# Splitting the softmax reciprocal's release and moving the normalisation stages later in an attention loop

**Trace summary.** How to read it: one execution, slowest core, us unless ns; L and a number is a source line. 1 busy time by engine, 2 the same in 40 slices (tenths; PEclk the granted TensorE clock), 3 DMA queues, 4 the chain that set the end, 5 groups by cost and what they waited for, 6 DMA issues and landing times.

```text
span 4309.3 us, 42401 instructions; the slowest of 8 cores (4290.3 to 4309.3 us)
## 1 busy us (share of the span) xinstructions
PE 2757.7 (64%) x10880; PEld 949.3 (22%) x10880; DVE 2087.7 (48%) x3211; ACT 2440.6 (57%) x2878; POOL 671.6 (16%) x1234
## 2 busy tenths in 40 slices
PE   0597666575651796666675743466666676767686
PEld 0241111111110341111111111122222222323232
DVE  2113333332333023333333334878786868777795
ACT  1227557464641327465564624867676867676783
POOL 1010000000000000000000022333332323333340
PEclk9998889888875899788888876787878787878798
DMA  5120010101022110000101037434353434434451
GB/s 105 40 30 2 4 41 3 41 3 41 3 52 72 36 20 3 25 19 4 41 3 41 3 73 114 60 61 81 59 84 65 73 69 69 74 64 76 61 85 48
DMA packets 202281, 199.21 MB, mean 46 GB/s; under 512 B 23488, under 2 KB 166848, under 8 KB 202048
## 3 DMA queue, kind: packets, MB, share of 16 engines
q0 software_dynamic: 169792, 95.82, 17.4%
q1 hardware_dynamic: 32256, 100.68, 7.0%
HBM read 249.13 MB, written 33.55 MB: 66 GB/s over the span
## 4 chain that ended last, share of the span: by engine, by line
PE 28%; DVE 19%; DVEq 17%; ACT 14%; issue 8%; DMA 7%; ACTq 6%; POOL 1%; SPq 0%; POOLq 0%
ACT PTb L507 8%; PE pAT L521 6%; PE pA L323 5%; DMA xstream<-x 5%; DVE rbsb L400 5%; DVEq L402 5%; PE pA L494 5%; PE pBT L523 4%; DVEq L900 3%; PE pA L955 3%; DVEq L845 3%; DVE ft L869 3%; DVE fki L901 3%; PE pA L357 3%; ACTq L858 2%
## 5 line engine op out<-in xcount | busy, mean ns | idle before, releaser
L507 ACT ACTIVATE PTb<-pA,negB 128x1024 bf16<-128x1024 f32 x1024 | 1108.5, 1113 | 717.2 <-PE pA L497 704.5
L817 PE MATMUL pA<-xn,w1s 128*128 128x512 bf16 x2048 | 634.5, 471 | 474.2 <-ACT ft L832 455.5
L680 POOL DMA_DIRECT2D w1s<-w x1024 | 560.9, 582 | 1070.6 <-PE pA L817 1044.8
L521 PE MATMUL pAT<-PTb,vtm 128*65 128x512 bf16 x1024 | 446.1, 436 | 250.8 <-ACT PTb L507 163.6
L955 PE MATMUL pA<-w2b,gbuf 128*128 128x512 bf16 x2048 | 481.4, 396 | 93.4 <-ACT gbuf L923 93.4
L494 PE MATMUL pA<-qfm,kfm 64*128 64x512 bf16 x1024 | 432.0, 432 | 61.5 <-DVEq L595 59.1
L523 PE MATMUL pBT<-PTb,vtm 128*65 128x512 bf16 x1024 | 443.2, 433 | 0.0
L497 PE MATMUL pA<-qfm,kfm 64*128 64x512 bf16 x1024 | 432.5, 432 | 0.0
L817 PEld LDWEIGHTS pA<-xn,w1s 128*128 128x128 bf16 x2048 | 220.0, 112 | 856.3 <-issue 718.1
L388 DVE COPY uAB<-pAT 65x512 f32<-65x512 f32 x64 | 43.9, 687 | 677.7 <-PE pBT L523 646.9
L466 POOL DMA_DIRECT2D attn<-stgB x64 | 33.5, 523 | 1925.6 <-PE pBT L523 865.6
(11 more groups left out here) (79 smaller groups left out, 3358.6 us busy)
## 6 DMA issues: line engine op xcount, KB each, us to landing
w1s<-w POOLq DMA_DIRECT2D x1024, 64.0 KB, 2.6
xstream<-x SPq DMA_DIRECT2D x64, 512.0 KB, 3.8
x1rd<-x1s SPq DMA_DIRECT2D x64, 512.0 KB, 4.6
x1s<-x1t SPq DMA_DIRECT2D x32, 512.0 KB, 3.0
out<-outt SPq DMA_DIRECT2D x64, 256.0 KB, 2.2
wstr<-wqkv POOLq DMA_DIRECT2D x96, 128.0 KB, 5.4
w2b<-w POOLq DMA_DIRECT2D x32, 256.0 KB, 25.6
attn<-stgB POOLq DMA_DIRECT2D x64, 64.0 KB, 1.9
```

The source lines that it names most:

```text
L507: sc.activation(PT[:, kt % 2, :], pA[:, off:off + 1024], AF.Exp, bias=negB[:, 0:1], scale=SCALE).then_inc(c_s.sem, 1)
L521: t.matmul(pAT[0:65, :], lhs[:, 2 * pr, :], PT[:, kt % 2, 0:512], start=(kt == 0), stop=(kt == NKT - 1), skip_group_check=True)
L680: gp.dma_start(out=w1s[:, sl, dc, :], in_=w1[dc * 128:(dc + 1) * 128, grp * 256:(grp + 1) * 256]).then_inc(c_lw[sl].sem, 16)
L817: ins = t.matmul(pA[:, hb * 512:(hb + 1) * 512], w1s[:, sl, dc, (hm % 2) * 128:(hm % 2 + 1) * 128], xn2[:, bi % 2, dc, :], start=(dc == 0) ...
```

**Timings so far.**

| what | value |
|---|---|
| time, median of 2 runs | 4393.59 us (4361.09 to 4426.1) |
| the profiled execution's own time | 4311.57 us |
| its span on the slowest core | 4309.3 us |
| TensorE matmul busy | 2757.7 us (64%) |
| ScalarE busy | 2440.6 us (57%) |
| VectorE busy | 2087.7 us (48%) |
| exponential, line 507 | x1024, 1113 ns each |
| reciprocals, lines 400 and 401 | x64 each, 3344 and 3285 ns each |
| broadcast matmul, line 413 | x128, 465 ns each |
| attention, scores and V matmuls | x1024 each, 432 to 436 ns each |
| granted TensorE clock, 0 to 380 us | 0.98 |
| granted TensorE clock, 805 to 1240 us (attention) | 0.84 |
| granted TensorE clock, 2100 us to the end | 0.80 |

**Reference program.**

```python
def _L0_attn_ref(x, w_qkv, b_qkv, w_proj, b_proj):
    qkv = x @ w_qkv + b_qkv
    ...
    attn = jnp.einsum('bhqd,bhkd->bhqk', q, k) * SCALE
    attn = jax.nn.softmax(attn, axis=-1)
    out = jnp.einsum('bhqk,bhkd->bhqd', attn, v)
    ...
    return out @ w_proj + b_proj
...
x = x + _L0_attn_ref(_layernorm(x, axis=-1), ...)
x = x + _L0_ffn_ref(_layernorm(x, axis=-1), ...)
```

**Change tried.** The two reciprocals of a pair signal VectorE's counter one by one, each through its own instruction, where before a drain and a separate instruction signalled once after both. Stage 0 (the broadcast of A) now waits for A's reciprocals alone, and stage 2 (the broadcast of B) for the later of B's reciprocals and A's multiply. In the key loop, the four stages move from tiles 4, 6, 8, 10 to tiles 8, 10, 12, 14.

```diff
                     with nc.allow_low_precision(reason="softmax denom recip as bf16 bcast operand"):
-                        v.reciprocal(rbsb[64:65, 0:512], uAB[64:65, 0, :])
-                        v.reciprocal(rbsb[64:65, 512:1024], uAB[64:65, 1, :])
-                    v.drain()
-                    v.engine_nop().then_inc(c_v.sem, 1)
+                        v.reciprocal(rbsb[64:65, 0:512],
+                                     uAB[64:65, 0, :]).then_inc(c_v.sem, 1)
                 p.on("vector", ev)
                 c_v.n += 1
-                return ucp, c_v.n
+                rvA = c_v.n
+
+                def ev(v):
+                    with nc.allow_low_precision(reason="softmax denom recip as bf16 bcast operand"):
+                        v.reciprocal(rbsb[64:65, 512:1024],
+                                     uAB[64:65, 1, :]).then_inc(c_v.sem, 1)
+                p.on("vector", ev)
+                c_v.n += 1
+                return ucp, (rvA, c_v.n)
...
                 if st == 0:
-                    att_guards["_bc0"] = emit_bc(pr, rval, 0)
+                    att_guards["_bc0"] = emit_bc(pr, rval[0], 0)
                 elif st == 1:
                     att_guards["_mul0"] = emit_mul(pr, att_guards["_bc0"], 0)
                 elif st == 2:
-                    att_guards["_bc1"] = emit_bc(pr, att_guards["_mul0"], 1)
+                    att_guards["_bc1"] = emit_bc(pr, max(rval[1], att_guards["_mul0"]), 1)
...
-                    tmarks = {4: 0, 6: 1, 8: 2, 10: 3}
+                    tmarks = {8: 0, 10: 1, 12: 2, 14: 3}
```

**Forecast.** Bound between head pairs by TensorE's wait at A's broadcast, not by TensorE or ScalarE. 314 us for inner pairs plus 8 us for block ends, less some 12 us: 310 us off 4393.59 us, predicting 4085 us, range 4010 to 4180 us.

**Outcome.** New time over old: 0.9395, so faster.

The changed kernel took 4091.5 us (median of 11 runs, 4053.43 to 4172.62), beside 4406.98 us for the kernel before (10 runs, 4309.69 to 4426.1). In some executions the cores of one die (cores 0 to 3 or 4 to 7), or of both, showed a lower granted clock and the time was some per cent longer; the medians take these in, while each ratio here is of the executions without them. The ratio is 0.9395, with a 95% interval from 0.9318 to 0.9472. The four quickest executions of the changed kernel took 4053.43 to 4058.08 us, the two quickest of the kernel before 4309.69 and 4313.05 us. The profiled execution took 4099.15 us.

A forecast was written before the change was run, and what follows sets the result against it.

The forecast's parts named there:

- The cause: TensorE's broadcast of A's reciprocals at tile 4 waits for both reciprocals: 250.6 us over 64 pairs, about 3.3 us per inner pair.
- The two rivals: Follow-up expectations: only the signal helps (later tiles alone: ratio above 0.98); only later tiles help (signal alone: 0.965 or more).
- the 5.6 us: Per inner pair: 4.4 us of ScalarE's standing plus 1.2 us for about three half-clock tiles; 314 us over 56 pairs.
- The block ends: At the 8 block ends the broadcast of A hides behind B's reciprocals: about 1 us each, 8 us.
- The other side: TensorE without pauses gets half clock throughout: pair 25.6 us, 0.8 us more, time 4440 us; slower by over 2%: 0.02.
- The pair read: The one inner pair the forecast took as its period, from one L401 to the next: 24.79 us.
- The pair left over: Inner pair after the change: 24.79 us less 5.6 us, leaving about 19.2 us.
- With no pause before it: Without a pause, about three TensorE tiles per inner pair take 1.14 us instead of 1.54 us: 1.2 us.
- The 12 us: Taken off the gain for the broadcasts that now fall into a tighter attention loop: some 12 us.

**Why the prediction was right, and what it over-counted.**

**The cause was right.** The forecast was that TensorE's broadcast of A's reciprocals, placed at the next pair's key tile 4, waited for both reciprocals, and that this wait would go in the 56 inner pairs (those whose tail runs inside the next pair; the other 8 are block ends). The main cause of the gain is that. On core 0 the waits of this broadcast fell from 251.5 us over 64 pairs to 41.8 us, all of it in the 8 block ends, and the mean inner pair from 24.4 to about 20.0 us. Both halves of the change showed it by themselves. With only the stages moved to later tiles the inner waits were gone, and the inner pairs took 19.95 us on the core with the highest granted clock (ratio 0.940). With only the signal of each reciprocal separate they took 19.98 to 20.21 us (ratio 0.936). The two rivals, that only the signal or only the later tiles free TensorE, both fell. The wait had been 3.56 us: the separate signal comes 3.3 us sooner, which takes all but 0.27 us of it, and the later tiles come 4.5 us later, which takes all of it.

**The size follows from the wait and the clock behind it.** Of the 5.6 us that the forecast gave for an inner pair, 3.56 us is TensorE's wait, and the other 2.0 us is what it took the half clock behind the wait to cost (0.8 us of ScalarE's standing, and 1.2 us for three slow tiles). With the stages two tiles later and one joint signal for both reciprocals, core 4's mean inner wait was 1.22 us instead of 3.26 us, and the pair 20.95 us instead of 24.41 us: 2.04 us less waiting gave 3.46 us. The other 1.4 us went with the half clock: behind the broadcast it came in all 56 inner pairs before, and in 7 with the shorter wait. The matmul rows agree with what the Trainium skill says in "TensorE: Matmul & The Clock Gate", Part 1, What's actually happening: the default state is the throttled one, and activity releases it; here the matmuls after the long wait took 0.60 us, and later 0.39 us.

**The block ends were right.** Forecast: 1 us each. Measured: from copy to B's multiply 11.08 us before, 9.92 us after, 1.16 us each. The run with only the later tiles kept 11.08 us, so these 9 us are the separate signal's own.

**The other side didn't come.** The strongest rival was that TensorE without pauses would be granted half clock throughout, and a pair would take 25.6 us. In a pair without a clock drop the granted clock was 1.00 over 19.5 us.

**The term that was too large: 5.6 us for each inner pair.** The forecast sum was 310 us less. Cores 0 to 5 of the two profiled runs give a mean span of 4298.9 us before and 4042.6 us after, 256 us less, and the ratio of 0.9395 says about the same (6.05% of 4310 us is 261 us). That the forecast time of 4085 us lies so near the measured 4091.5 us is partly luck. It was counted from a median of 4393.59 us of two scattered executions. Counted from the two quickest of the kernel before, some 4310 us, the same sum gives 4000 us, and the quickest four of the changed kernel took 4053 to 4058 us. An inner pair gave 24.47 - 19.98 = 4.5 us, and the 1.1 us between are three mis-sized parts of that one term:

- The pair read took 24.79 us; the mean over all cores' inner pairs was 24.47 us. That is 0.3 us, or 18 us over 56 pairs.
- The pair left over was put at 19.2 us. The shortest take 19.5 us: 0.3 us, 17 us. At the boundary ScalarE stands 1.16 us, since the next pair's first scores are issued behind the last V matmul.
- "With no pause before it" was false. The pause of 1.25 us at the boundary between two pairs was there before and still is. On cores 0 to 5 it is followed by half clock in 23 to 31 of 56 pairs, at 1.0 us each: 0.5 us on average, 27 us. Before, half clock followed it in 17 to 20 of 56 pairs and cost nothing: on core 0 the broadcast then waited 2.62 us instead of 3.56 us, and the pair took 24.37 us beside 24.41 us. With the wait gone, the slow tiles lengthen the pair.

The 12 us that the sum took off for broadcasts in a tighter loop offset a part of this. The traced broadcast cost ScalarE nothing: its eight exponentials around it ran without a stand. So 314 us less the 62 us of the three parts for the inner pairs, and 9 us for the block ends, give 261 us.

The third point rests on runs. With the pause split into 0.69 and 0.22 us, and the next scores issued ahead, all 56 pairs of every core took 19.1 us, and the two quickest executions 4000 and 4003 us. With the pause made 1.92 us, 49 to 52 of 56 pairs had half clock, and the inner pairs averaged 21.1 to 21.2 us. The Trainium skill tells a like case in "TensorE: Matmul & The Clock Gate", A second HAM failure mode: psum-queue depth-cycling: short idle times between groups of matmuls, and a clock that goes to and fro. The two pair lengths, with the same 1.25 us pause in front, agree with it.

Why one pair drops and the next doesn't, after the same pause, no run here shows. The pause is not the whole of it: with the stages at tiles 6 to 12, half clock followed the same 1.25 us pause in only 3 to 7 of 56 pairs on cores 2 to 7. Of the 0.87 us by which the scores issued ahead and the split pause took a pair from 19.98 to 19.11 us, 0.4 us is that a pair at full clock is shorter (19.11 instead of 19.5 us), and 0.5 us that none has half clock. The changed kernel with the scores ahead and one signal for both copies wasn't run, so these aren't divided between the two edits.

**What to carry to other kernels.**

When an in-order engine waits inside another stage's stream, ask two things of the trace: how long the wait is, and what each cure is worth against it alone. Moving the consumer later and signalling earlier are one cure twice when each about covers the wait. Take the mean period over all iterations, not one pair's, and count as given back only the clock whose pause really goes. A slow stretch in front of a wait is free as long as the wait absorbs it; once the wait is cured, it costs its full length.

**What the runs showed of the hardware that was not expected.**

- Half clock after a pause comes in shares. With the stages at tiles 8 to 14 and separate signals of the reciprocals, none of 448 pairs had it after 0.69 and 0.22 us (there the next pair's scores were also issued ahead), about half after 1.25 us (23 to 31 of 56), and nearly all after 1.92 us (49 to 52 of 56).
- A pause's length alone doesn't decide it. With the stages at tiles 6 to 12 and one joint signal, the boundary pause of 1.25 us was followed by half clock in only 3 to 7 of 56 pairs on cores 2 to 7, and the wait of 1.28 us in mid-pair by half clock in 6 to 8; 42 to 46 pairs kept full clock through both. In the kernel before, the same boundary pause was followed by half clock in 17 to 20 of 56, and the wait of 2.6 to 3.56 us in mid-pair in all.
- In the changed kernel, the wait of 67.8 us that the trace laid to the copies (54 times 1.25 us) was bounded as much by the exponential: with the copies' signals split, the pause stayed at 1.25 us and its releaser was ScalarE.
